# Emptying the key and query banks with two relus on ScalarE, and a second schedule for the last attention groups

**Profiler page.** One profiled execution on the slowest core, in us unless ns is written; L12 is line 12 of the kernel. 1 busy time (PEld: TensorE's weight loads), 2 busy tenths in 40 slices (PEclk: granted clock), 3 DMA queues, 4 the chain that ended last, 5 costly groups with the idle time before them and its releaser, 6 DMA issues.

```text
span 896.7 us, 18991 instructions
## 1 busy us (share of the span) xinstructions
PE 766.1 (85%) x5580; PEld 714.9 (80%) x5581; DVE 436.7 (49%) x1145; ACT 365.6 (41%) x858; POOL 419.8 (47%) x484
## 2 busy tenths in 40 slices
PE   3878279888888877687599999999999999999992
PEld 2766268777677765566599999999999999999992
DVE  3567187878686877543233333333333333333430
ACT  3766265455645420100144434444443444344340
POOL 4237766473727256100036364555445364554644
PEclk7899698999999986766699999999999999999997
DMA  4436355455545343221789999999999999999973
GB/s 153 130 126 202 125 192 176 157 194 163 199 153 179 122 148 126 90 75 65 229 243 255 254 260 258 245 275 248 258 244 262 259 247 253 248 272 249 261 185 40
DMA packets 82113, 175.32 MB, mean 196 GB/s; under 512 B 10386, under 2 KB 42132, under 8 KB 82068
## 3 DMA queue, kind: packets, MB, share of 16 engines
q1 hardware_dynamic: 47700, 128.16, 44.0%
q0 software_dynamic: 27168, 37.70, 20.9%
q10 hardware_dynamic: 7200, 8.92, 3.6%
HBM read 120.28 MB, written 54.46 MB: 195 GB/s over the span
## 4 chain that ended last, share of the span: by engine, by line
PE 57%; DVE 11%; DMA 10%; ACT 8%; issue 6%; POOL 5%; SPq 1%; POOLq 1%; ACTq 0%; DVEq 0%
PE ps_y L1064 18%; PE ps_h L1064 17%; PE ps_o L1064 7%; DMA out<-ys,token_u 5%; DMA xg<-rows_by_expert 4%; PE ps_q L1064 4%; PE ps_x L1223 3%; POOL rows_by_expert L512 3%; ACT xa L575 3%; PE ps_o L1164 2%; PE ps_g L1105 2%; PE ps_k L1064 2%; DVE qs L878 2%; PE ps_t L1075 1%; ACT kf L592 1%
## 5 line engine op out<-in xcount | busy, mean ns | idle before, releaser
L546 POOL DMA_INDIRECT out<-ys,token_u x142 | 220.8, 1555 | 310.5 <-ACT ys L699 129.1
L1064 PE MATMUL ps_y<-w2s,hts 128*128 x1704 | 221.2, 285 | 0.0
L1064 PE MATMUL ps_h<-xgs,w1b 128*128 128x256 f32 x1704 | 214.4, 282 | 3.0 <-DVE xgs L1035 3.0
L1064 PEld LDWEIGHTS ps_h<-xgs,w1b 128*128 128x128 f32 x1704 | 207.6, 190 | 3.8 <-DVE xgs L1035 3.8
L1064 PEld LDWEIGHTS ps_y<-w2s,hts 128*128 128x128 f32 x1704 | 208.6, 188 | 0.0
L512 POOL DMA_INDIRECT rows_by_expert<-xa,slot_u x124 | 129.8, 1047 | 102.6 <-DVE slot_u L819 67.5
L1040 DVE SCALAR_TENSOR_TENSOR hts<-ps_h,hts 128x512 fp32r<-128x512 f32 x142 | 97.3, 686 | 118.7 <-ACT hts L693 118.5
L1064 PE MATMUL ps_k<-wkq,xns 128*128 128x264 f32 x384 | 69.1, 317 | 54.7 <-DVE kf L743 45.7
L699 ACT ACTIVATE ys<-ps_y,factor 128x256 f32<-128x256 f32 x142 | 59.6, 471 | 131.8 <-PE ps_y L1064 114.9
L1064 PEld LDWEIGHTS ps_k<-wkq,xns 128*128 128x128 f32 x384 | 55.3, 197 | 68.1 <-DVE kf L743 54.1
L693 ACT ACTIVATE hts<-ps_h 128x512 fp32r<-128x512 f32 x142 | 85.5, 602 | 43.7 <-PE ps_h L1064 43.7
(11 more groups left out here) (156 smaller groups left out, 809.3 us busy)
## 6 DMA issues: line engine op xcount, KB each, us to landing
w1b<-w_split SPq DMA_DIRECT2D x142, 512.0 KB, 5.3
xg<-rows_by_expert SPq DMA_DIRECT2D x71, 266.0 KB, 5.0
xt<-in_L_attn_x SPq DMA_DIRECT2D x16, 512.0 KB, 3.8
wraw<-in_L_ffn_W ACTq DMA_DIRECT2D x32, 256.0 KB, 3.3
w_split<-w1p SPq DMA_DIRECT2D x32, 256.0 KB, 3.9
xr<-in_L_attn_x SPq DMA_DIRECT2D x16, 512.0 KB, 4.3
out<-xr SPq DMA_DIRECT2D x16, 512.0 KB, 2.7
out<-ys,token_u POOLq DMA_INDIRECT x142
```

Source lines behind the costliest of these rows:

```text
L546: pool.indirect_dma_start(out_tokens, bass.IndirectOffsetOnAxis(ap=token_u[:, k, s:s + 1], axis=0), ys[:, k, s], None, compute_op=ALU.add) ...
L1064: ins = nc.tensor.matmul(out, stationary(s_), moving(m_), start=first and i == 0, stop=last and i == len(PASSES) - 1)
```

**Old kernel.**

- time, median of 3 runs: 897.41 us (896.09 to 898.72)
- the profiled execution, own time: 898.49 us
- its span: 896.7 us
- PE busy: 766.1 us (85%)
- DVE (VectorE) busy: 436.7 us (49%)
- ACT (ScalarE) busy: 365.6 us (41%)
- POOL (GpSimd) busy: 419.8 us (47%)

**Reference program.**

```python
xn = layernorm(x)
q, k, v = xn @ Wq.T + bq, xn @ Wk.T + bk, xn @ Wv.T + bv     # 16 heads of 16
q, k = elu(q) + 1, elu(k) + 1
kv    = einsum('bthd,bthe->bhde', k, v)
denom = einsum('bthd,bhd->bth', q, k.sum(axis=1))
attn  = (einsum('bthd,bhde->bthe', q, kv) / clip(denom, 1e-6)) @ Wo.T + bo
# experts: the two largest of xn @ Wg, softmax over them
ffn   = sum over the token's 2 experts of weight * (relu(xn @ W1[e]) @ W2[e])
out   = x + attn + ffn
```

**Patch.** ScalarE writes relu(-z) and relu(z) of keys and queries together, 512 columns each, from the two adjoining banks; TensorE may write the banks again after these and the copy of the logits. The exponential and VectorE's sum run in SBUF over both. Keys have a ring of 3 tiles and stand in one tensor with the queries. The sums follow the projection by 2 slots in place of 3. The last groups (from 10) have slots of their own: the next group is turned and split, into a second buffer, before this one is projected. A pair's bias product is one over 512 columns. The residual rows are loaded and output rows stored in half groups, with 3 buffers. The first 36 sends have a semaphore of their own, and the write of xa's group 6 waits for these alone. The steps at a sequence's end come one slot earlier, the tables' computation later, and the load of x's second group moves to ScalarE's queue.

```diff
-LAG = 3
+LAG = 2
+KRING = 3
+XR = 3
+TAIL = 10
...
-        WEIGH, SCALE, TURN, SPLIT, PROJECT, ADD = 7, 9, 11, 12, 13, 14
+        WEIGH, SCALE, TURN, SPLIT, PROJECT, ADD = range(6)
+        STEADY = (7, 9, 11, 12, 13, 14)
+        LAST = (6, 9, 10, 11, 15, 16)
+
+        def attention(x, what, after=0):
+            for g in range(GROUPS):
+                if x == NT + TILES * g + (STEADY if g < TAIL else LAST)[what] + after:
+                    return g
+            return None
...
+        FIRST_SENDS = ORDER_ROWS + CHOICES * (TILES - SUB)
...
         def out_bank(g, pair):
-            if g >= GROUPS - GB and pair == 1:
+            if g >= TAIL and pair == 1:
                 return ps_q[:, :].rearrange("p (a c) -> p a c", c=C)
             return ps_o[:, :, :]
...
+        def query_parts(g):
+            return qs_last if g > TAIL and (g - TAIL) % 2 else qs
...
                     pool.indirect_dma_start(pairs_dram, bass.IndirectOffsetOnAxis(ap=index, axis=0),
-                                            xa[:, (2 * w + t // TILES) % XRING, t % TILES, :], None).then_inc(sent[w % 3], 16)
+                                            xa[:, (2 * w + t // TILES) % XRING, t % TILES, :], None
+                                            ).then_inc(first_sent if w == 0 and t < TILES else sent[w % 3], 16)
...
                 if n >= XRING:
                     w = n // 2 - 3
-                    act.wait_ge(sent[w % 3], sent_through(w))
+                    if n == XRING:
+                        act.wait_ge(first_sent, 16 * FIRST_SENDS)
+                    else:
+                        unit_sent(act, w)
                     act.wait_ge(kx_used, TILES * (n - XRING + 1))
...
-            def key(i):
-                act.wait_ge(zk_ready, i + 1)
-                wait(act, kx_used, i - TILES + 1)
-                nc.scalar.activation(kf[:, i % TILES], ps_k[:, 0:C], ACT.Relu, scale=-1.0).then_inc(kneg_ready, 1)
+            def signed_parts(i):
+                act.wait_ge(z_ready, i + 1)
+                wait(act, kx_used, i - KRING + 1)
+                if i % TILES == 0:
+                    wait(act, q_turned, HALVES * (i // TILES - QRING + 1))
+                nc.scalar.activation(key_and_query(i), ps_kq[:, :, 0:C], ACT.Relu, scale=-1.0).then_inc(negative_ready, 1)
+                wait(act, kq_ready, i - 1)
+                nc.scalar.activation(positive[:, i % 2], ps_kq[:, :, 0:C], ACT.Relu).then_inc(positive_ready, 1)
...
+            def exponential(i):
+                act.wait_ge(negative_ready, i + 1)
+                nc.scalar.activation(key_and_query(i), key_and_query(i), ACT.Exp, scale=-1.0).then_inc(exp_ready, 1)
...
-            def key(i):
-                dve.wait_ge(logits_copied, i + 1)
-                dve.wait_ge(kexp_ready, i + 1)
-                nc.vector.scalar_tensor_tensor(out=kf[:, i % TILES], in0=ps_k[:, 0:C], scalar=1.0, in1=kf[:, i % TILES],
-                                               op0=ALU.add, op1=ALU.max).then_inc(k_ready, 1)
...
+            def key_query(i):
+                dve.wait_ge(positive_ready, i + 1)
+                dve.wait_ge(exp_ready, i + 1)
+                nc.vector.tensor_tensor(key_and_query(i), key_and_query(i), positive[:, i % 2], ALU.add).then_inc(kq_ready, 1)
...
-            def keys(i):
-                wait(pe, k_ready, i)
-                wait(pe, logits_copied, i)
-                project(i, ps_k[:, 0:KG], slice(0, KG)).then_inc(zk_ready, 1)
-
-            def queries(i):
-                wait(pe, q_ready, i)
-                project(i, ps_q[:, 0:C], slice(KG, KG + C)).then_inc(zq_ready, 1)
+            def keys_and_queries(i):
+                wait(pe, negative_ready, i)
+                wait(pe, positive_ready, i)
+                wait(pe, logits_copied, i)
+                project(i, ps_k[:, 0:KG], slice(0, KG))
+                project(i, ps_q[:, 0:C], slice(KG, KG + C)).then_inc(z_ready, 1)
...
             def output_projection(g, pair):
...
+                nc.tensor.matmul(bank, ones_two[:, :], bo_both[:, :].unsqueeze(1).to_broadcast([2, 2, C]), start=True, stop=False)
                 for a_ in range(2):
                     cols = slice((2 * pair + a_) * P, (2 * pair + a_ + 1) * P)
-                    nc.tensor.matmul(bank[:, a_], ones_two[:, :], bo_both[:, :], start=True, stop=False)
```

More of the change, by code:

```diff
@@ L222, in block_kernel @@
         xn_ready, xn_turned, xn_hi, xn_split = sem("xn_ready"), sem("xn_turned"), sem("xn_hi"), sem("xn_split")
[L223 to L225 removed]
+        z_ready, negative_ready, positive_ready, exp_ready, kq_ready, logits_copied, kx_used = (
+            sem(n) for n in ("z_ready", "negative_ready", "positive_ready", "exp_ready", "kq_ready", "logits_copied", "kx_used"))
         g_copied, kb_made, g_turned, gt_copied, kv_ready, ksum_copied, kv_biased, kv_masked, m_ready, m_hi, m_split = (
@@ L232, in block_kernel @@
                              "q_split", "o_ready", "o_added"))
-        xr_in, out_stored = [sem("xr_in0"), sem("xr_in1")], [sem("out_stored0"), sem("out_stored1")]
+        xr_in, out_stored = [sem(f"xr_in{k}") for k in range(XR)], [sem(f"out_stored{k}") for k in range(XR)]
         top_found, top_apart, top_exp, top_at, at_copied, den_made, chosen_ready, either_ready = (
@@ L242, in block_kernel @@
                              "front_made", "front_summed", "fronts_ready"))
-        sent = [sem(f"sent{k}") for k in range(3)]
+        sent, first_sent = [sem(f"sent{k}") for k in range(3)], sem("first_sent")
         t_step, table_ready = sem("t_step"), sem("table_ready")
@@ L360, in store_w1, with load_xr, store_out @@
                     sp.dma_start(w1_dram[e, u][:, h], w1p[:, :, u * BLOCK:(u + 1) * BLOCK].bitcast(F32)).then_inc(w1_stored, 16)
-            def load_xr(g):
-                if g < 2:
+            def load_xr(g, pair):
+                j = 2 * g + pair
+                if j < XR:
                     sp.wait_ge(proj_split, 1)
[L365 to L370, removed]
+                wait(sp, out_stored[j % XR], 16 * (j // XR))
+                sp.dma_start(xr[:, j % XR], x_rows[g][:, 2 * pair:2 * pair + 2]).then_inc(xr_in[j % XR], 16)
+            def store_out(g, pair):
+                j = 2 * g + pair
+                sp.wait_ge(o_added, j + 1)
+                sp.dma_start(out_rows[g][:, 2 * pair:2 * pair + 2], xr[:, j % XR]).then_inc(out_stored[j % XR], 16)
             for at in range(SLOTS):
@@ L376, in _ @@
                     store_w1(at // 8, at % 8 // 4)
-                g = attention(at, ADD - 5)
+                for pair in range(2):
+                    g = attention(at, ADD, pair + 1)
+                    if g is not None:
+                        store_out(g, pair)
+                g = attention(at, ADD, -5)
                 if g is not None:
-                    load_xr(g)
-                g = attention(at, ADD + 1)
+                    load_xr(g, 0)
+                g = attention(at, ADD, -2)
                 if g is not None:
-                    store_out(g)
+                    load_xr(g, 1)
             a_ended(sp)
@@ L488, in name_tokens @@
             def name_tokens(w):
-                wait(pool, sent[w % 3], sent_through(w - 3) if w >= 3 else 0)
+                if w >= 3:
+                    unit_sent(pool, w - 3)
                 pool.tensor_copy(unit_rows(w)[:, :, TOKEN], token_id[:, w]).then_inc(token_written, 1)
@@ L518, in _ @@
                 w, u = unit(at)
-                if w is not None and u == 1:
+                if w is not None and u == (0 if w == UNITS - 1 else 1):
                     name_tokens(w)
                 if w == UNITS - 1:
-                    if 2 <= u:
-                        send(w, u - 2, 6)
+                    if 1 <= u <= 6:
+                        send(w, u - 1, 6)
                 elif w is not None and u >= 3:
@@ L529, in _ @@
             for k, s in enumerate(out_stored):
-                pool.wait_ge(s, 16 * GROUPS // 2)
+                pool.wait_ge(s, 16 * len(range(k, 2 * GROUPS, XR)))
             pool.wait_ge(table_ready, 4)
@@ L578, in leading_xn @@
             def leading_xn(n):
-                wait(act, zq_ready, TILES * (n - 1))
+                wait(act, z_ready, TILES * (n - 1))
                 for h in range(HALVES):
@@ L630, in leading_q @@
             def leading_q(g):
-                wait(act, o_ready, 2 * g)
+                wait(act, o_ready, 2 * (g if g <= TAIL else g - 1))
+                if g > TAIL:
+                    act.wait_ge(z_ready, TT)
                 for h in range(HALVES):
                     act.wait_ge(q_turned, HALVES * g + h + 1)
-                    nc.scalar.copy(qs[:, HI, h], ps_t[:, h, :]).then_inc(q_hi, 1)
+                    nc.scalar.copy(query_parts(g)[:, HI, h], ps_t[:, h, :]).then_inc(q_hi, 1)
             act.dma_start(staged[:, :, 0:C], rows(wk)).then_inc(proj_raw, 16)
             act.dma_start(staged[:, :, KG:KG + C], rows(wq)).then_inc(proj_raw, 16)
```

(106 more changed lines are left out.)

87 lines of the change are left out of this document (41 added, 46 removed).

**After the run.** New time over old: 1.0395, so slower.

The changed kernel took 931.38 us (median of 4 runs, 928.37 to 940.8) against 897.7 us before: ratio 1.0395, 95% interval 1.0318 to 1.0471. It is slower by 4%; 862 us had been forecast.

What follows compares the result with a forecast made beforehand. It took PE (85% busy), its waits for VectorE at the key bank, GpSimd's first sends and the projection gaps as bounds. Savings 13 + 17 + 2 (ahead of the first sends) + 5 = 37, less 2, gave 862 us, range 847 to 881.

Steps and rivals of the forecast that it cites:

- new waits on ScalarE: Allowance taken off the summed savings for added waiting on ScalarE: 2 us.
- Banks: I give back 0.4 us for 44 tiles: 17 us: Main loop, key and query banks: PE no longer waits for VectorE to free them, saving 0.4 us per tile, 17 us.
- the row of waits named for it: PE's longest named wait, up to 300 us: for VectorE's pass over the key bank, which ends the bank's use.
- About 13 us saved, all on the chain: GpSimd's first sends, 88.4 to 101.9 us: eight sends and one round of deviations drop out, saving about 13 us.
- 36 of 44 sends: ScalarE's write of xa's group 6: it needs only 36 of 44 sends, so eight drop out.
- The tail: Output projections after the main loop: merged bias products and no gap in the last two groups, 5 us saved.
- one period for all groups: Output projections after the main loop: about 12.5 us per group against 12.85, the last two without a gap.
- The named way to the other side: ScalarE holding both banks makes PE wait 0.5 us more per tile, 32 us against 18 saved: 911 us; slower 0.05.

**Why the prediction was wrong.**

The forecast was 862 us, 847 to 881, with 0.91 on faster. The kernel went from 897.7 to 931.4 us (ratio 1.0395, 1.0318 to 1.0471). By the kernels measured in between, a step of VectorE's program in a new place cost 41 us, the two joint relus cost 29, and all the rest of the change saved 36.

**The main cause is a step of VectorE's program that the forecast did not weigh at all; all it set aside for new waits on ScalarE was 2 us.** In odd slots (each slot is one tile's turn in the loop) VectorE forms the low part of a chunk of expert weights. The change moved this from ahead of its pass over the keys to behind the new sum, which waits for ScalarE's exponential. ScalarE's next instruction after that exponential is the issue of a DMA into the buffer that the low part is read from. So ScalarE stood, 57.9 us in the loop (13.1 before), at an issue that nothing was in a hurry for, and TensorE waited behind it for the banks: 77.0 us. With that step put back ahead of the sum the kernel took 890.5 us, 41 us less. With VectorE's order left as changed and only the DMA's issue moved one slot later it took 890.4 us, the same 41 us. Two separate ways to end the stand at the issue give the same time, so the stand is the cause. The reorder is a difference of the two kernels that can be read before any run; the forecast counted each engine's work per tile and never laid the two programs' orders side by side.

The Trainium skill ("PSUM — Partial Sum Buffer", section "Engine vs sequencer instructions") says that the queues of ScalarE and VectorE are strict FIFO. The trace agrees: the normalizing at 230.94 us started only after the DMA issue at 230.43, though ScalarE had been free since 227.97 us. The issue itself had waited for VectorE's low part, from 229.73 to 230.40 us.

**"Banks: I give back 0.4 us for 44 tiles: 17 us" was wrong in sign.** The step was that TensorE, no longer waiting for VectorE to empty the key and query banks, would need 0.4 us less per tile. There was hardly that much to win: the row of waits named for it, 31.4 us in 11 times for VectorE's key pass from 100 to 340 us, holds one wait of 15.8 us, which is TensorE's side of ScalarE's stand at the first sends and so belongs to another term of the sum. The other ten waits sum to 15.6 us, and those at the query bank to 4.7. With everything else of the change kept and that order mended, the old passes over the banks gave 861.8 us and the joint relus 890.5: they cost 29 us. The forecast took VectorE's part in freeing a bank for the price of the hand-over. At tiles 52 and 53, where TensorE is held up, the time from ScalarE's start to TensorE's is 1.32 us with joint relus and 1.42 us with the old passes, so 0.10 us was won. What was lost is overlap: with two banks handed over apart, ScalarE works on the keys while TensorE writes the queries, and its next relu starts 1.02 us after TensorE's first key matmul; the joint relu starts 1.79 us after it. The round trip grew from 2.44 to 3.11 us. Adding just that wait to the old passes cost 16 us (878.0 against 861.8), and handing the banks over one by one with the two new relus saved 14 (876.2 against 890.5). That is about half of the 29 us; each of these differences is uncertain by 4 to 7 us. The other half comes with the two relus, the joint exponential and the later sum, and was not divided further. Its cause stays open.

Part of the 29 us is matmul time at a lower clock. Over the same 39 tiles (24 to 63), TensorE idled 37.8 us with joint relus and 27.0 with the old passes, and its matmuls also took 173.2 us against 164.4, at a granted clock of 0.88 against 0.92 on average. Why the clock was lower is not shown. With the two relus taken bank by bank TensorE idled as long as with the joint ones, 37.0 us, yet had 0.93, and its matmuls took 160.2 us.

**"About 13 us saved, all on the chain" for the first sends was too large.** In the changed kernel the stretch from tile 16 to tile 20 did become shorter, by 8.6 us (30.9 to 22.3), but by then the loop was 18.7 us late, and ScalarE's write there waited for the low part of a weight chunk (2.92 us), not for a send. In the kernel with the low parts formed first and the old passes over the banks (861.8 us), whose loop is early, waiting for the first sends alone shortened ScalarE's stand from 16.2 to 10.7 us, and the whole kernel by an amount that the runs do not resolve (861.8 against 864.4 us); by tile 63 the two traces were level (303.7 and 303.1 us). The forecast dropped eight sends and one round of deviations, as if the write needed only the earlier sends. But that round forms the shift that the write itself reads, and 25 of the unit's 28 sends stand ahead of it. (The forecast's 36 of 44 sends are 20 of 28 in the program; the eight that drop out are the same.) The trace of the kernel before had this to read: the shift is formed at 98.9 us and the write starts at 104.9, so at most about 6 us were to be won.

**The tail was under-sized, but right in kind.** Forecast were 5 us; from the last tile's relu to the expert stage's first load of rows it took 93.4 us after and 104.9 before, 11.5 us less. The forecast's reading that the turn of a later group follows an inversion and a scaling of about 3 us and then stands ahead of the projection is what the trace shows. The chain of waits of the changed kernel near the end of the tail:

```profile
437.68 0.72 PE ps_kq L1197
438.40 2.87 PE ps_kq L1093 x12
441.46 0.51 issue
442.19 0.56 DVE inv L896
442.78 1.24 DVE kqf L901
444.06 1.97 PE ps_t L1180 x8
446.03 0.72 PE ps_o L1197
446.75 2.86 PE ps_o L1093 x12
449.61 0.72 PE ps_kq L1197
```

The last projection ends at 441.27, the turn starts at 444.06 (2.8 us), and the period is 11.9 us (437.68 to 449.61) where 12.5 had been forecast and 12.85 stood before. The bias product over 512 columns took 0.72 us in place of two of 0.51. The step that was mis-sized is one period for all groups: the four before this turn took 43.1 us together (turns from 400.92 to 444.06, 9.4 to 11.9 us each), and in the kernel before four took 54.8 us (347.60 to 402.36, 12.2 to 16.4 us each), so 11.6 us less.

**The named way to the other side was near.** It was that ScalarE, holding both banks, makes TensorE wait 0.5 us more per tile, 32 us in all. It had 5% for slower and 911 us. The joint relus did cost 29 us; but the rest of the change saved 36 us where this path allowed 18, so that with the low parts' order mended the kernel took 890.5 us, and the order added 41.

The kernel with the low parts' order mended and the old passes measured 861.8 us, the forecast number. That is luck: its gain has nothing from the joint relus and little from the first sends. By its trace the loop's start is 4.7 us earlier, its last relu starts at 303.7 us instead of 324.0, and the tail from there is 8.2 us shorter (96.7 against 104.9). Which of the other edits (the sums two slots behind the projection, the steps in earlier slots, the larger buffers) shortened the loop was not tested.

**What to carry to other kernels.**

When a diff moves steps within one engine's program, write the wait that each moved step serves beside it, and look for a cycle through another engine's program: a DMA issue in a compute engine's queue is a blocking instruction like any other, and its wait should have ended a slot before it is reached. Two banks that are filled and emptied one after the other are a pipeline of two; merging their passes saves an instruction's start and gives up that overlap, and this is worth measuring against the round trip, not against either engine's busy time. A long total of waits for one engine can hold a single long wait with another cause: look at the times and the longest before taking a share of it per tile. When a wait for many transfers is cut to a few, read what else the waiting instruction needs and where that stands in the sender's program.

**What the runs showed of the hardware.**

A ScalarE pass over 256 columns of PSUM took 0.384 us and over 512 columns 0.597 us (medians of 64), so the second 256 columns cost 0.213 us, 0.83 ns each, and doubling a pass saved 0.17 us. The Trainium skill ("ScalarE: Activation LUTs", section "What ACT_TABLE_LOAD costs") gives 0.833 ns per element, with which this agrees; its 186 ns for an activation with immediate operands would be an estimate of 0.61 us for 512 columns, close to the 0.597 here.

The granted clock takes one of two levels, and the averages mix them. In the changed kernel one tile's 12 projections took 1.79 us where the clock was 1.00 (2.4 GHz, 228.5 to 230.3 us) and 2.94 us where it was 0.50 (1.2 GHz, 236.1 to 239.1 us).

The average fell together with TensorE's busy time in one comparison: from 200 to 300 us it was 0.95 in the kernel before, with PE busy 85 us, and 0.85 in the changed kernel, with PE busy 75 us. Idle time alone does not give it. From tile 24 to tile 63 TensorE idled 27.0 us at 0.92 (old passes), 28.6 us at 0.94 (kernel before), 37.0 us at 0.93 (two relus per bank), 37.8 us at 0.88 (joint relus, low parts first) and 53.2 us at 0.85 (changed kernel).

An indirect DMA send holds GpSimd's program for 1.27 us, 0.96 us busy and 0.30 us to the next, so an operation of 0.2 us behind such a row comes late: in the 861.8 us kernel ScalarE stood 10.7 us for it.
